# Three matmuls into an unused bank ahead of the transposes of y of each graph

### Which function is being tuned?

```python
h = jnp.maximum(_layernorm(x, axis=-1), 0.0)
# L0: top1 = argmax(mean(h) @ router_w + router_b); out = adj @ (h @ expert_w[top1])
#     y = relu(batchnorm per expert (out))
x = x + _L0_gnn_ref(h, adj, ...)
h = jnp.maximum(_layernorm(x, axis=-1), 0.0)
# L1: q, k, v = h @ Wq.T, h @ Wk.T, h @ Wv.T in 16 heads of 32
#     a = q @ k.T * scale + 2 * adj; rows that are all zero give zero
#     o = softmax(a) @ v; result = o @ Wo.T
x = x + _L1_gnn_ref(h, adj, adj, Wq, Wk, Wv, Wo)
return x
```

### Which lines change?

Ahead of y0 of every graph from the third on (b > 1, 30 graphs), TensorE issues three matmuls of a 128x128 piece of attn_hi with 512 columns of attn_hi each. They write ps_r whole, three times; nothing reads what they write. Before them TensorE waits until ScalarE has copied the scales of graph b-2 out of ps_r, which happened earlier in the order of the lists.

```diff
@@ -610,6 +610,7 @@
 FRAME = 100 * H
+FILLERS = 3
 FIRST = 400
@@ -1071,8 +1072,16 @@
     @block.tensor
     def _(pe):
+        def keep_clock(b):
+
+            wait_past(pe, scale_copied, 2 * (b - 1))
+            for n in range(FILLERS):
+                pe.matmul(ps_r[:], attn_hi[:, 0, 0:P], attn_hi[:, n], start=True, stop=True)
+
         def y_back(i, u, t):
             b = 2 * i + u
+            if t == 0 and (not isinstance(i, int) or b > 1):
+                keep_clock(b)
             pe.wait_ge(y_ready, b + 1)
             wait_past(pe, result_ready, NT * (b - 2) + t + 1)
             for k in range(KT):
```

### What does the profiler show before the change?

The page is one execution under the profiler, slowest core; times in us unless marked ns, Lnnn a source line. Parts: engine busy times, 40 slices in busy tenths (PEclk is TensorE's granted clock), DMA queues, the critical chain, the costliest instruction groups (busy, mean ns, idle before and its releaser), DMA issues.

```text
span 1695.6 us, 53128 instructions
## 1 busy us (share of the span) xinstructions
PE 1506.8 (89%) x16642; PEld 1292.2 (76%) x16642; DVE 1317.2 (78%) x4145; ACT 1225.8 (72%) x3569; POOL 1079.0 (64%) x1259
## 2 busy tenths in 40 slices
PE   4999999956898899998999888999989999999885
PEld 3888888846777787887788777778778788787774
DVE  5555555555888888888888888888888888888884
ACT  4555555515787888888878788887788888888874
POOL 3333433324666777777777777777667777777764
PEclk9999999977999999999999999999999999999998
DMA  5444444324787667777767677776766777776765
GB/s 182 141 146 145 136 136 136 124 75 82 140 152 147 143 147 154 155 161 157 151 145 151 146 148 156 154 154 142 152 145 142 154 152 161 160 158 144 152 115 112
DMA packets 599202, 243.98 MB, mean 144 GB/s; under 512 B 545906, under 2 KB 562290, under 8 KB 599154
## 3 DMA queue, kind: packets, MB, share of 16 engines
q1 hardware_dynamic: 599154, 243.38, 63.0%
HBM read 75.52 MB, written 33.55 MB: 64 GB/s over the span
## 4 chain that ended last, share of the span: by engine, by line
PE 18%; POOL 18%; issue 14%; ACT 11%; SPq 8%; DMA 5%; DVE 3%; POOLq 1%; ACTq 0%; DVEq 0%
POOL prob L846 9%; SPq L773 7%; PE ps_g L1105 6%; ACT prob L918 5%; DMA pt<-prob 5%; PE ps_o L1156 5%; POOL ot L851 3%; ACT prob L926 2%; PE ps_g L1179 2%; POOL out_t L817 2%; PE ps_g L1123 2%; POOL v L835 2%; POOL bias L807 2%; PE ps_g L1092 1%; ACT h2t L890 1%
## 5 line engine op out<-in xcount | busy, mean ns | idle before, releaser
L846 POOL TENSOR_TENSOR prob<-prob 128x512 f16<-128x512 f32 x512 | 599.6, 1188 | 238.1 <-ACT prob L926 229.1
L918 ACT ACTIVATE prob<-a,least 128x256 f32<-128x256 f32 x1024 | 511.0, 505 | 79.2 <-POOL prob L846 55.1
L1006 DVE CUSTOM_DVE_ANT_0 a<-ps_s,bias 128x256 f32<-128x256 f32 x1024 | 377.6, 418 | 38.6 <-PE ps_s L1137 38.1
L1105 PE MATMUL ps_g<-h2t,attn_hi 128*128 128x256 f32 x2048 | 350.0, 295 | 0.6 <-DVE h2t L980 0.6
L926 ACT ACTIVATE prob<-prob 128x512 f16<-128x512 f32 x512 | 310.5, 624 | 48.3 <-DMA pt<-prob 48.3
L1014 DVE TENSOR_REDUCE nonzero<-a 128x2 f32<-128x512 f32 x512 | 334.6, 680 | 2.9 <-issue 1.8
L1105 PEld LDWEIGHTS ps_g<-h2t,attn_hi 128*128 128x128 f32 x2048 | 298.8, 200 | 3.8 <-DVE h2t L980 1.0
L1156 PE MATMUL ps_o<-pt,v 128*32 128x256 f16 x6144 | 188.0, 276 | 32.5 <-DMA pt<-prob 32.5
L1105 PE MATMUL ps_g<-h2t,attn_lo 128*128 128x256 f32 x1024 | 213.7, 292 | 0.0
L918 ACT ACTIVATION_READ_ACCUMULATOR prob<-a,least 128x1 f32 x1024 | 198.4, 194 | 2.6 <-issue 2.6
L1156 PEld LDWEIGHTS ps_o<-pt,v 128*32 128x32 bf16 x6144 | 158.8, 98 | 52.1 <-issue 39.7
(11 more groups left out here) (108 smaller groups left out, 2553.1 us busy)
## 6 DMA issues: line engine op xcount, KB each, us to landing
x_in<-in_x SPq DMA_DIRECT2D x32, 512.0 KB, 4.3
out_t_scratch<-out_t SPq DMA_DIRECT2D x32, 512.0 KB, 3.0
h<-in_x SPq DMA_DIRECT2D x32, 512.0 KB, 5.1
out_t<-out_t_scratch SPq DMA_DIRECT2D x32, 512.0 KB, 4.2
out<-result SPq DMA_DIRECT2D x64, 256.0 KB, 2.3
adj_t_in<-in_adj_t SPq DMA_DIRECT2D x32, 256.0 KB, 3.2
adj_in<-in_adj SPq DMA_DIRECT2D x32, 256.0 KB, 5.2
pt<-prob SPq DMA_TRANSPOSE x512, 3.2
```

The costliest lines, as they stand in the source:

```text
L846: pool.tensor_tensor(prob16[:, h % 4, 1], prob[:, h % PROBS], prob16[:, h % 4, 0], ALU.subtract).then_inc(p_lo_ready, 1)
L918: op = act.activation(prob[:, h % PROBS, t], a[:, h % AS, t], ACT.Exp, bias=least[:, h % AS, t:t + 1], scale=-1.0, accum_out=row_sum[:, u, ...
L1006: op = dve.tensor_tensor_reduce(a[:, h % AS, t], ps_s[:, h % QUAD, t], bias[:, u, t], -1.0, BIG, ALU.add, ALU.min, least[:, h % AS, t:t + 1])
L1105: op = pe.matmul(ps_g[:, QK_BANK[t], w * N:(w + 1) * N], (attn_hi, attn_lo)[s][:, w * KT + k, t * P:(t + 1) * P], h2t[:, m, k], start=((s, ...
```

### What were the times without the change?

| | us |
|---|---|
| median of three runs | 1703.66 (1700.61 to 1704.51) |
| the profiled execution, its own time | 1697.39 |
| its span in the profile | 1695.6 |
| TensorE matmul busy | 1506.8 (89%) |
| VectorE busy | 1317.2 (78%) |
| ScalarE busy | 1225.8 (72%) |
| GpSimd busy | 1079.0 (64%) |
| 128x128 by 128x512 matmul L1179 attn_hi, mean of 512 | 0.409 |
| mean granted TensorE clock, share of full | 0.97 |

### What was predicted before the run?

TensorE was taken to bound the stretch; 9 to 14 of 30 graphs paying the fillers' 0.69 us made 6 to 10 us, 8 taken, for a predicted 1711.5 us, range 1696 to 1725.

### Faster or slower?

Change in run time: +0.9%.

The changed kernel takes 1716.11 us (median of six runs, 1713.34 to 1722.09) against 1702.27 us before (median of six, 1698.09 to 1704.51): a ratio of 1.009, 95% interval 1.0068 to 1.0112, so 13.8 us more between the medians. The profiled execution took 1713.34 us, its span is 1711.5 us, and the mean granted clock is 0.964 (0.97 before).

The account below looks back on a forecast made before the run.

Parts of the forecast that it names:

- the sign: Whole kernel: slower by over 0.2%, chance 0.63; within 0.2%, 0.17; faster by over 0.2%, 0.2.
- Size of the fillers: TensorE's queue behind the projection: three 512-column matmuls at about 0.23 us each cost 0.69 us a graph.
- They lie on a chain to r1, and the wait stays as long: First transposes through VectorE to second transposes: TensorE's 2 us wait moves later by 0.69 us, staying as long.
- Absorbed where the clock holds: At TensorE's 1.12 us wait for a transposing DMA: with the clock at 2.4 GHz, the fillers' 0.69 us vanish.
- Paid in 9 to 14 graphs, and as many falls as before: Graphs falling to 1.2 GHz after the 2 us wait: 9 to 14 of 30 pay 0.69 us, 6 to 10 us altogether.
- The strongest other way: At the 2 us wait: fillers avert falls, some 14 graphs gain 0.6 to 0.7 us, near 1694 us; faster 0.2.

### Why the sign and the mechanism were right, and the number of falls wrong

**Main cause.** The three fillers push the transposes of y, and with them VectorE's add, moments and r1 (the second of its two adds of the result, for which TensorE waits 2 us ahead of the second transposes), back by 0.69 us. A graph whose clock holds absorbs this in the wait for the transposing DMA, 1.12 us long before and 0.44 us after. A graph whose clock falls to 1.2 GHz behind the 2 us wait on r1 has lost that slack to the slow matmuls already, and pays. From the end of the wait on r1 to the transposes of h TensorE takes 7.69 us (median) with a fall, with and without the fillers; without a fall it took 7.50 us before and 6.82 us with the fillers, which is their 0.69 us taken back. In the profiles a graph with a fall went from 40.07 to 40.65 us, one without from 39.87 to 39.83 us, and the graphs with a fall rose from 13 to 18 of 29. With seven further matmuls inside the wait on r1, so that the clock did not fall there, the same three fillers at the same place cost nothing: 1700.0 us, against 1701.47 us with the seven alone, 1716.11 us for the changed kernel and 1702.93 us before.

**Size of the fillers.** Forecast 0.69 us, from matmuls of equal size that advance the queue by 0.23 us; measured 0.69 us (1106.83 to 1107.52). Right. The Trainium skill, "TensorE: Matmul & The Clock Gate", section "Back-to-back issue gap", puts the isolated gap for 512 columns at 2.4 GHz at 512/2.4 + 2.5 = 216 ns; the trace has 230 ns, and the trace is what was used.

**They lie on a chain to r1, and the wait stays as long.** Forecast that VectorE's 0.49 us wait for the transposes shows the path and TensorE's 2 us wait only moves. Measured 1.17 us at VectorE, and 1.92 and 2.06 us at TensorE. Right. With the same three matmuls moved behind the transposes the kernel took 1704.8 us, and the wait shrank to 1.23 us instead. The place that costs and the place that does not lie one instruction group apart.

**Absorbed where the clock holds.** Right: the DMA wait fell by 0.68 us and the graph did not grow. Six fillers (1.38 us) overran the slack there by 0.17 us a graph.

**Paid in 9 to 14 graphs, and as many falls as before.** This step failed. The range fits the kernel before, in which 13 of 29 graphs had a fall, though it was taken from 20 DMA waits for 29 waits on r1, and three of the 20 stand elsewhere, 28 to 29 us behind r1. But the number was expected to stay, as the fillers stand ahead of the wait with other work between. In the profiles 18 of 29 graphs had a fall, and by the mean clock of the runs (56 against 67 us lost) there are about six more per launch. Nor were the old falls left in place: five of the graphs that had one had none now, and ten others had one. A further fall costs little itself, 0.19 us by the rows (7.69 against 7.50 us), but it takes away the slack, so that the fillers' 0.69 us are paid in that graph too. Estimated from these rows, 19 falls in the whole of phase two at 0.69 us and five further falls at 0.19 us make 14.1 us; 13.8 us were measured between the medians. The forecast was 6 to 10 us, with 8 us taken, about 12 graphs at 0.69 us.

Why there are more falls is not settled. The traces show that the same wait of 1.92 or 2.06 us is followed by a fall in some graphs and by none in others, in both kernels, and that in the changed one nine graphs in a row had a fall (their waits end from 743.99 to 1070.50 us), where before never more than two in a row had. A graph that takes longer puts its next wait at another moment, and falls could repeat themselves that way. That is only argued; no run tested it. The Trainium skill, "TensorE: Matmul & The Clock Gate", section "What's actually happening", says of the slow matmuls at the start of a kernel that the same kernel shows a different number from run to run. No run here tests that for the start; over the whole kernel the mean clock of the 25 runs before lies between 0.963 and 0.970.

**The strongest other way**, that fillers avert the falls and give 9 us back, was wrong in both halves. Ahead of the first transposes the falls became more, not fewer. And with the falls averted by seven fillers in the wait and none elsewhere the kernel took 1701.47 us (ratio 0.9996, 0.9982 to 1.0009): no gain that can be measured. I had priced a fall at 1.7 us less the 1.07 us DMA wait, 0.6 to 0.7 us. The rows give 0.19 us: behind a fall the matmuls after the projections start 1.51 us late, not 1.7, and by running in one block they win back 1.31 us, which is the wait of 1.12 us and another 0.19 us that the two halves around the wait take longer.

### What carries over to other kernels?

Work put in to hold the clock belongs inside the wait that lets it fall, where it cost nothing here (and won nothing that can be measured either); ahead of an instruction that another engine already waits for, it moves the whole chain. Before paying for the clock, sort the repeats of a loop by whether the clock fell and compare their lengths, and the rows behind the fall: 1.71 us lost by TensorE were worth 0.19 us here, as the next wait for a DMA gave most of them back. Slack is spent once: two delays that are each nearly free alone can cost in full together, so a delay has to be priced in the repeats where the slack is already gone.

### What did the runs show of the hardware?

Two findings had not been expected. Waits of about 2 us between streams of matmuls at 2.4 GHz were enough for a fall to 1.2 GHz in 14 of 30 graphs of the kernel before, and waits of 1.22 to 1.38 us at the same place, with three more matmuls ahead of them, brought none in 30 graphs. And with three more matmuls (0.69 us) a graph ahead of that wait, and the wait itself as long as before, falls came in 18 of 29 graphs instead of 13 in the profiles.
